# Routed feed-forward after cross-attention: a ring of seven index and weight buffers cut to four, and one VectorE step moved back in the order

## What was changed

The constant `NWS` goes from 7 to 4, so `ws` and `ti` have four buffers each instead of seven. `t_w` of routed tile r therefore waits for `yo` and for the four sends of tile r-4 (before: r-7). The plan time of `ye` goes from quarter 7.35 to 7.6 of its tile. `lo` of quarter 2 of the next tile has plan time 4 + 2 + 1.4 = 7.4, so on VectorE `ye` now comes after that `lo` and no longer before it.

```diff
-NX, NP, RG, NWT, NXT, NWS, NYO, NF, NFX = 5, 8, 5, 4, 3, 7, 3, 10, 15
+NX, NP, RG, NWT, NXT, NWS, NYO, NF, NFX = 5, 8, 5, 4, 3, 4, 3, 10, 15
...
             on(c + 1.4, "lo", c)
             on(c + 4.1, "down", c)
-        on(7.35, "ye")
+        on(7.6, "ye")
         if kind == "routed":
             on(8.7, "yT")
             on(8.8, "yo")
```

## What the kernel has to compute

```python
x = x + cross_attention(layernorm(x), ctx, ctx, mask)
xf = layernorm(x)
scores = sigmoid(xf @ gate_w + bias); top_scores, top_idx = top_k(scores, 2)
w = top_scores / (sum(top_scores) + 1e-6)     # scattered to 8 columns
eo = gelu(xf @ up_w[e] + up_b[e]) @ down_w[e] + down_b[e]
combined = sum_e(0.1 * eo * w[e])
shared = (gelu(xf @ sw_up + sb_up) @ sw_down + sb_down) * 0.1
out = shared + combined; out = out / (max|out| + 1e-6)
x = x + out
```

## The kernel as it stood

| what | value |
| --- | --- |
| median of 3 runs | 900.84 us (900.68 to 901.24) |
| the profiled execution: its time, its span | 900.84 us, 899.1 us |
| mean granted clock | 0.961 |
| TensorE busy | 813.0 us, 90% |
| VectorE busy | 648.3 us, 72% |
| ScalarE busy | 653.0 us, 73% |
| GpSimd busy | 557.8 us, 62% |
| DMA | 128.84 MB, 143 GB/s |
| `yo` to `send`: GpSimd idle before L1157 | 121.7 us over 156 |
| VectorE idle before `ye` of routed tiles (L1054) | 38.0 us over 39 |

### Its profile

The page is one execution under the profiler, slowest core; times in us unless marked ns, Lnnn a source line. Parts: engine busy times, 40 slices in busy tenths (PEclk is TensorE's granted clock), DMA queues, the critical chain, the costliest instruction groups (busy, mean ns, idle before and its releaser), DMA issues.

```text
span 899.1 us, 21771 instructions
## 1 busy us (share of the span) xinstructions
PE 813.0 (90%) x7005; PEld 552.8 (61%) x7005; DVE 648.3 (72%) x1767; ACT 653.0 (73%) x1185; POOL 557.8 (62%) x647
## 2 busy tenths in 40 slices
PE   3899999999999999999877739999999999999994
PEld 1355555555555555554455427888888887888673
DVE  6756678777687777856664457777777777777797
ACT  3377887877778777876695629888888888888630
POOL 7267566787878788776565723156566665657531
PEclk9999999989999999999997869999999999999998
DMA  3533543352222222211001124567777777881973
GB/s 107 173 118 106 167 142 124 100 164 63 63 76 73 60 77 84 69 57 48 26 24 53 51 85 148 227 235 255 248 251 250 259 266 259 309 285 50 255 217 105
DMA packets 101382, 128.84 MB, mean 143 GB/s; under 512 B 21143, under 2 KB 81367, under 8 KB 95255
## 3 DMA queue, kind: packets, MB, share of 16 engines
q1 hardware_dynamic: 92183, 108.04, 37.5%
q0 software_dynamic: 9088, 19.42, 6.1%
HBM read 78.79 MB, written 40.56 MB: 133 GB/s over the span
## 4 chain that ended last, share of the span: by engine, by line
PE 63%; issue 10%; DVE 8%; POOL 8%; ACT 7%; another core or an unknown queue 2%; SPq 1%; DMA 0%; ACTq 0%; DVEq 0%; POOLq 0%
PE bank L1291 8%; PE bank L1276 6%; ACT prob L734 5%; POOL y_scratch L1157 5%; PE bank L1373 4%; PE bank L1371 4%; PE bank L1372 4%; PE bank L1382 4%; PE bank L1383 4%; PE bank L1384 4%; PE bank L1296 3%; PE bank L1308 3%; PE bank L1269 3%; PE bank L1251 2%
## 5 line engine op out<-in xcount | busy, mean ns | idle before, releaser
L734 ACT ACTIVATE prob<-bank,padb,sc 120x512 f32<-120x512 f32 x256 | 178.1, 776 | 78.5 <-PE bank L1296 67.2
L1157 POOL DMA_INDIRECT y_scratch<-yo,ti x156 | 157.8, 1012 | 121.7 <-DVE yo L1067 84.8
L1135 POOL TENSOR_SCALAR_AFFINE_SELECT prob<-prob 120x512 f32<-120x512 f32 x256 | 161.6, 634 | 86.2 <-ACT prob L734 80.5
L804 DVE TENSOR_REDUCE nm<-bank 128x4 f32<-128x480 f32 x256 | 150.4, 650 | 67.9 <-PE bank L1276 67.9
L1046 DVE TENSOR_TENSOR gl<-gf,gh 128x512 fp32r<-128x512 f32 x220 | 147.2, 686 | 27.5 <-ACT gh L780 20.2
L1150 POOL DMA_INDIRECT xs_scratch<-x2r,idx x128 | 127.8, 999 | 49.6 <-issue 33.0
L780 ACT ACTIVATE gh<-gf 128x512 fp32r<-128x512 f32 x220 | 138.5, 630 | 5.1
L775 ACT ACTIVATE gf<-bank,wt 128x512 f32<-128x512 f32 x156 | 105.9, 679 | 28.4 <-PE bank L1373 15.1
L1291 PE MATMUL bank<-qblk,kT 32*120 32x512 f32 x512 | 115.1, 647 | 0.1
L775 ACT ACTIVATE gf<-bank,shb 128x512 f32<-128x512 f32 x64 | 43.5, 680 | 47.3 <-remote 20.3
L1276 PE MATMUL bank<-kblk,qT 32*128 32x480 f32 x512 | 72.3, 631 | 0.9 <-DMA kblk<-kT 0.9
(11 more groups left out here) (194 smaller groups left out, 1683.0 us busy)
## 6 DMA issues: line engine op xcount, KB each, us to landing
wt<-w_scratch SPq DMA_DIRECT2D x39, 1032.0 KB
xt<-xs_scratch SPq DMA_DIRECT2D x39, 280.0 KB
w_scratch<-x2t SPq DMA_DIRECT2D x8, 1024.0 KB
wt<-y_scratch SPq DMA_DIRECT2D x28, 256.0 KB, 4.9
xs_scratch<-padc SPq DMA_DIRECT2D x15, 280.0 KB, 3.9
x<-in_x SPq DMA_DIRECT2D x16, 256.0 KB, 3.0
qblk<-qT SPq DMA_DIRECT2D x64, 64.0 KB
x_scratch<-x SPq DMA_DIRECT2D x16, 256.0 KB, 2.4
```

The source lines that it names most:

```text
L734: e.activation(prob[u % NP][0:LK, :], banks[bi][0:LK, :], ACT.Exp, scale=sc[0:LK, 0:1], bias=padb[0:LK, t:t + 1]).then_inc(a_ex, 1)
L804: e.tensor_reduce(nm[:, g, i // 2, :], bk[:, 0:480].rearrange("p (j k) -> p j k", j=4), AX.X, ALU.max, negate=True).then_inc(v_mx, 1)
L1135: e.affine_select(out=pv, in_=pv, compare_op=ALU.is_ge, fill=0.0, base=0, pattern=[[0, 4], [1, 128]], channel_multiplier=-1).then_inc(p_cu ...
L1157: e.indirect_dma_start(y_dram, bass.IndirectOffsetOnAxis(ap=ti_[r % NWS][:, c:c + 1], axis=0), yo_[r % NYO][:, c, :], None).then_inc(d_y[r ...
```

## Measured

The edit cost 0.61% of the run time.

The changed kernel takes 903.6 us (median of 16 runs, 900.24 to 908.53); the kernel before, run beside it, took 898.0 us (median of 16, 892.81 to 909.88). The ratio is 1.0061, 95% interval 1.0043 to 1.0081: slower by about 0.6%, or 5.5 us. Single executions of the kernel before differ by up to 1.9%, so stages of two single profiles are compared only where rows name the cause.

What follows compares the result with a forecast made beforehand. TensorE was taken to bound 560 to 800 us, a chain through VectorE 524 to 540 us. 900.84 - 0.7 plus a few tenths of new waits gave 900.3 us, range 898.4 to 903.6.

Steps and rivals of the forecast that it cites:

- a landing takes at most about 1.46 us on quiet queues: Ring of 4: landing bound taken after the very last send, against 1.65 us left before `ti`; may be longer under load.
- a few tenths of new waits: In the sum for the whole kernel: a few tenths of a us added by new waits, against 0.7 us gained.
- has about 1.4 us of idle time per 6.45 us tile to absorb that: Routed tiles, ring of 4: VectorE's idle time, about 1.4 us per tile, can absorb landings longer than 1.46 us.
- The strongest rival: Landing under load about 3.5 us: 1.9 us wait, 0.5 unabsorbed, 35 tiles, some 17 us, 918 us; slower side's chance 0.20.
- Exchanging `ye` and `lo`: Early tiles: TensorE starts some 0.7 us sooner; routed tiles: `ye` starts about 675.2 instead of 675.03, TensorE not held up.
- The gain forecast from it (0.7 us): Early tiles, near 538.23 us: TensorE starts some 0.7 us sooner, and most of it should reach the end.

## Review

### Why the prediction was wrong

It forecast 900.3 us, no change to speak of, where the kernel became slower by 0.6% (ratio 1.0061; from 900.84 us that would be 906.3).

**The main cause is the ring of four.** With seven buffers for `ws` and `ti`, VectorE never waited for a send. With four, the computation of a tile's target rows stands 1.65 us behind the issue of the last send whose landing it needs. That is enough for most tiles, but in the changed kernel nine landings took 1.8 to 3.3 us, and VectorE waited 10.2 us in all for them. The step in the order alone, with seven buffers kept, took 897.07 us beside 899.25 before (ratio 0.999) and had no such wait; with the ring cut as well the same chip took 904.88 us; the ring cut alone took 922.5 us.

**The step that failed: "a landing takes at most about 1.46 us on quiet queues", with "a few tenths of new waits".** The figure came from one landing, after the last send of the kernel, when the weight loads were over. It was used as the length of a landing, and load was allowed for in words only. The landing events of the traces, of which they hold only a part, show a common value of 1.27 us and a tail of up to over 3 us beside it. The tail was there before the change: in the kernel before, the sends of 18 of the first 35 tiles landed later than 1.65 us, in the kernel with only the order changed those of 12, and nothing waited for them. The figure that was needed was that of the slow landings, not that of one on quiet queues.

What makes a landing late was found in part. With the megabyte loads of weights cut to 16 columns per row, the waits fell from 9 and 12 to three (4.1 us), and the time was that of the kernel before (ratio 0.9994, interval 0.9971 to 1.0016; small loads with the ring of seven were not run). But another thing goes with several of the longest waits. In all three tiles that were still late, and in five of the nine of the changed kernel (6.4 of the 10.2 us), a packet of the sends started within 0.03 us of the end of a packet of 8 or 16 KB of an instruction queue, which had run for 0.64 to 1.15 us. That such packets make a landing late fits these times, but was not tested by a run. The Trainium skill, "DMA: Bandwidth & Descriptors", section "Queues, rings and completion order", says that each DMA engine takes packets in turn from the queues that have work for it, a whole packet at a time; a packet of 4 bytes that starts just as one of 16 KB ends agrees with it. The same page of the Trainium skill, "DMA: Bandwidth & Descriptors", section "Anatomy of one DMA", adds that the completion, not the setup, dominates the fixed cost, and can be surprisingly long when the target is HBM. The trace agrees in part: in the landing of 3.42 us the last packet ended 1.86 us after the issue, and the wait for it ended 1.56 us after that, where in tiles on time the last packet ends after 0.92 us and the landing follows by 1.27 us.

**The step that failed second: VectorE "has about 1.4 us of idle time per 6.45 us tile to absorb that".** Idle time within a tile is not a buffer that a late start can draw on freely. With only two `gf` buffers, a late `lo` holds back `gelu` (by 1.14 us in one tile), `hi`, the next `lo`, and behind it `ye`, which the change had just moved there; a wait of 1.44 us before `ti` made `ye` 1.18 us late and held TensorE for 0.90 us. In the kernel before, 0.44 us lay between the end of `ye` and the transposes that read it. With a third `gf` buffer the waits before `ti` stayed (12.9 us), but the kernel took 900.26 instead of 904.88 us, and a wait of 2.01 us made `ye` only 0.85 us late: with one `gf` buffer more, VectorE's idle time absorbed 1.16 us of it, not far from the 1.4 us of the prediction.

**The strongest rival named the right mechanism and the wrong shape.** It put a wait of 1.9 us into each of 35 tiles, of which 0.5 us would show, for 17 us. Landings of 2.9 to 3.3 us occurred, but in five tiles, and each made its tile 1.2 to 1.6 us longer.

**What was right.** Exchanging `ye` and `lo` puts TensorE's waiting `down` right behind `lo` in the early tiles, and holds nothing up in the routed ones. The gain forecast from it (0.7 us) is too small for these runs to show.

**What no one expected.** The two edits are not additive: the new place of `ye` costs nothing and softens the ring. In the old order a late VectorE holds back `yo` and its sends, but not `ye`, on which the next weight load waits. The load then goes out before the last send, the landing takes 4.3 to 5.3 us, the next wait is longer, and every second tile takes 9 us or more. In the new order `ye` is held back with them, and one late landing costs one long tile. Holding the load back in the old order cut the waits from 49.7 to 19.1 us and the extra time, by the medians, from 23.3 to 11.2 us; but the ratio fell only from 1.0165 to 1.0136, within the intervals. So the early load explains the longest waits; its share of the time is open, and the rest was not found.

### What to carry to other kernels

Before shortening a ring that is freed by a DMA, measure the distance from the end of the last issue to the new wait and hold it against the slow landings under the traffic of that stage, not against one on quiet queues. An in-order engine's idle time absorbs a late start only if nothing behind it is coupled back by a ring of two: follow the late instruction through the next tile before calling its wait free. Look at what releases a large load: where it could overtake the small transfers that the next step waits for, holding it back cut the waits here from 49.7 to 19.1 us.

### What the runs showed of the hardware

- Landings of four indirect stores of 64 KB each, from the end of the last issue: 1.27 us as the common value. Beside 1,032 KB loads (DMA share 0.7 to 0.8) 9 to 12 of 35 tiles waited for a landing of 1.6 to 3.5 us; with those loads cut to 8 KB (share 0.3 to 0.4), 3 of 35 did, two of them for 3.23 and 3.42 us.
- Packets of 16 KB of the queue q8 instruction, 0.9 to 1.4 us long, come every 20 to 32 us in all these kernels. In five of the nine late landings of the changed kernel, and in all three with the small loads (one of them behind 8 KB of q14), a packet of the stores starts just as such a packet ends. Others of these packets fell into landings that were on time.
- 4.3 to 5.3 us for a landing when the 1,032 KB load was issued 0.55 to 0.7 us before the end of the last issue (once 1.3 us before it, once 0.1 us after it), instead of 0.8 to 0.9 us after it.
- A ring wait of this kind can settle into a lasting alternation of tiles of 6.2 us and 9 to 10 us, and single runs of such a kernel differ far more (907.97 to 932.98 us) than those of the others.
